# Differential attention layers: quads of heads turned on VectorE in 32x32 blocks instead of on TensorE, with the tail's slots and GpSimd's order rearranged

### What does this kernel compute?

```
def layer(xc, p):
    wq, wk, wv, rw, wo, bob, dw, g1, bn1, w1, bb1, w2, bb2 = p
    ...
    qs = (xc @ wq.T).reshape(B, S, H, 2, F)
    ks_ = (xc @ wk.T).reshape(B, S, H, 2, F)
    scores = jnp.einsum('bqhif,bkhif->ibhqk', qs, ks_) * F ** (-0.5)
    atts = jax.nn.softmax(scores, axis=-1)
    att = atts[0] - dw * atts[1]
    vs = (xc @ wv.T).reshape(B, S, H, D // H)
    o = jnp.einsum('bhqk,bkhe->bqhe', att, vs)
    o = o / jnp.sqrt(jnp.mean(o * o, axis=(-2, -1), keepdims=True) + RMS_EPS) * rw
    xa = (o.reshape(B, S, D) @ wo.T + bob) * (1.0 - dw)
    xc = xa + xc
    h = _layernorm(xc, g1, bn1)
    h = jax.nn.gelu(h @ w1.T + bb1, approximate=False)
    xc = h @ w2.T + bb2 + xc
```

### Which lines change?

The quad is turned by VectorE straight from PSUM (a transpose of each 32x32 block of the 128x512 tile), so that tokens lie on partitions in each block and each group has its own 32 partitions; GpSimd then scales by the inverse row sums, subtracts the halves and packs two results of 16 features into a block of 32, which a second VectorE transpose turns back to features on partitions. The order of groups in the weights is laid out for it. The sum of squares of a token is now spread over four partitions, and four small TensorE matmuls against a 0/1 matrix `sel` add it up. ScalarE's quad copies and all TensorE transposes of quads and of `o_tok` are gone. Slots of the rest of the tail, and GpSimd's order, are changed; the statistics are spread over two slots.

```diff
+QUAD_TURNS = (18, 32, 46, 60)
 SCALE = float(F) ** -0.5
 RMS_EPS = 1.1920929e-07
...
@@ -322,17 +327,19 @@
                 if kt == 0:
                     pe.wait_ge(o_copied, n_it * 4 + q)
                 for j in range(4):
-                    last = mm(o_ps[32 * j:32 * j + VW, :], v_ops[par][:, kt, (4 * q + j) // 2, :],
+                    last = mm(o_ps[32 * j:32 * j + VW, :], v_ops[par][:, kt, 4 * (q // 2) + j, :],
                               probs[:, s % 4, j, :], start=kt == 0, stop=kt == 3)
                 last.then_inc(pv_done, 1)
 
-            def turn_quad(it, q, free, value):
-
-                pe.wait_ge(o_copied, it * 4 + q + 1)
+            def sum_parts(itt, free, value):
+
+                pe.wait_ge(sq_done, itt + 1)
+                pe.wait_ge(const_ready, 5)
                 pe.wait_ge(free, count(value))
-                for a in range(QT):
-                    last = tr(work3[:, a, :], oT_raw[:, q % 2, a * P:(a + 1) * P], ident[:])
-                last.then_inc(oq_ready, 1)
+                for r in range(4):
+                    last = mm(work_ps[SQ * r:SQ * r + SQ, 0:QT], sel[:], partial[:].rearrange("p (a r) -> p r a", r=4)[:, r, :],
+                              start=True, stop=True)
+                last.then_inc(su_ready, 1)
 
             def values(iv, free, value):
...
@@ -355,13 +362,6 @@
                     pe.wait_ge(xt_done, ip + 1)
                 pe.wait_ge(free, count(value))
                 mm(work_ps[:], wqk[:, which, :], xT[:], start=True, stop=True).then_inc((q_ready, k_ready)[which], 1)
-
-            def turn_o(itt, free, value):
-                pe.wait_ge(o_done, itt + 1)
-                pe.wait_ge(free, count(value))
-                for a in range(QT):
-                    last = tr(work3[:, a, :], o_tok[:, a, :], ident[:])
-                last.then_inc(ot_ready, 1)
 
             def project_o(itt, w, free, value):
...
@@ -399,34 +399,26 @@
 
                 w = wt[1 - par]
                 if n in DOWN_SLOTS and tail_end:
-                    down(it - 2, wt[par], DOWN_SLOTS.index(n), v_done if maxima else oq_taken, it + 2 if maxima else 4 * it - 1)
+                    down(it - 2, wt[par], DOWN_SLOTS.index(n), v_done if maxima else u_in_done, it + 2 if maxima else HT * (it - 1))
                 if n == 15 and tail:
-                    turn_quad(it - 1, 3, x2_done if tail_end else v_done, it - 1 if tail_end else it + 2)
-                if n == 18 and projections:
-                    turn_x(it + 2, oq_taken if tail else v_done, 4 * it if tail else 2)
-                if n == 22 and tail:
-                    turn_o(it - 1, xt_done if projections else oq_taken, it + 3 if projections else 4 * it)
-                if n == 25 and projections:
-                    project(it + 2, 0, ot_done if tail else xt_done, it if tail else it + 3)
-                if n == 28 and tail:
-                    project_o(it - 1, w, q_out if projections else ot_done, it + 3 if projections else it)
-                if n == 33 and projections:
-                    project(it + 2, 1, x1_done if tail else q_out, it if tail else it + 3)
-                if n == 36:
-                    turn_quad(it, 0, k_out if projections else x1_done, it + 3 if projections else it)
-                if n == 39:
-                    turn_quad(it, 1, oq_taken, it * 4 + 1)
-                if n == 41 and tail:
-                    turn_h(it - 1, oq_taken, it * 4 + 2)
+                    sum_parts(it - 1, x2_done if tail_end else v_done, it - 1 if tail_end else it + 2)
+                if n == 17 and tail:
+                    project_o(it - 1, w, ms_done, it)
+                if n == 24 and projections:
+                    turn_x(it + 2, x1_done if tail else v_done, it if tail else 2)
+                if n == 27 and projections:
+                    project(it + 2, 0, xt_done, it + 3)
+                if n == 31 and projections:
+                    project(it + 2, 1, q_out, it + 3)
+                if n == 39 and tail:
+                    turn_h(it - 1, k_out if projections else x1_done, it + 3 if projections else it)
                 if n in UP_SLOTS and tail:
                     j = UP_SLOTS.index(n)
                     up(it - 1, w, j, u_in_done if j else ht_done, HT * (it - 1) + j if j else it)
-                if n == 57:
-                    turn_quad(it, 2, u_in_done if tail else oq_taken, HT * it if tail else it * 4 + 2)
                 if n == 59:
                     weigh_values(it, par, STEPS - 1)
                 if n == 61 and projections:
-                    values(it + 2, oq_taken, it * 4 + 3)
+                    values(it + 2, u_in_done if tail else k_out, HT * it if tail else it + 3)
 
             def item(it, par):
...
@@ -476,11 +467,6 @@
                     act.wait_ge(pv_done, count(it * STEPS + s - 3))
                 A(probs[:, s % 4, n % 4, :], st_ps[t % 3][:], ACT.Exp, scale=SCALE).then_inc(exp_done, 1)
 
-            def copy_quad(it, q):
-                act.wait_ge(pv_done, it * STEPS + 4 * (q + 1))
-                act.wait_ge(oq_ready, count(it * 4 + q - 1))
-                nc.scalar.copy(oT_raw[:, q % 2, :], o_ps[:]).then_inc(o_copied, 1)
-
             def keep_values(iv, par):
                 act.wait_ge(v_ready, iv + 1)
                 act.wait_ge(pv_done, count(STEPS * (iv - 1)))
@@ -502,7 +488,8 @@
             def scale_o(itt, w):
                 act.wait_ge(ot_ready, itt + 1)
                 act.wait_ge(t_loaded, 32 * (itt + 1))
-                A(oT[:], work_ps[:], ACT.Copy, scale=w[:, RW0:RW0 + 1]).then_inc(ot_done, 1)
+                act.wait_ge(wo_ready, itt)
+                A(oT[:], o_back[:], ACT.Copy, scale=w[:, RW0:RW0 + 1]).then_inc(ot_done, 1)
 
             def affine_h(itt, w):
...
@@ -524,21 +511,17 @@
                 w = wt[1 - par]
                 for m in range(TILES):
                     exps(it, m)
-                    if m in (19, 35, 51):
-                        copy_quad(it, m // 16 - 1)
                     if m == 0 and maxima and tail:
                         keep_values(it + 1, 1 - par)
-                    if m == 1 and tail:
-                        copy_quad(it - 1, 3)
-                    if m == issued(18) - 1 and projections:
+                    if m == issued(8) - 1 and tail:
+                        scale_o(it - 1, w)
+                    if m == issued(25) - 1 and projections:
                         copy_x(it + 2)
-                    if m == issued(22) - 1 and tail:
-                        scale_o(it - 1, w)
-                    if m == issued(26) - 1 and projections:
+                    if m == issued(28) - 1 and projections:
                         keep_projection(it + 2, 0)
-                    if m == issued(34) - 1 and projections:
+                    if m == issued(32) - 1 and projections:
                         keep_projection(it + 2, 1)
-                    if m == issued(41) - 1 and tail:
+                    if m == issued(40) - 1 and tail:
                         affine_h(it - 1, w)
                     for j, n in enumerate(UP_SLOTS):
...
@@ -581,22 +563,31 @@
                 dve.wait_ge(m_split, count(4 * (2 * (im - 1) + f) + 2))
                 V.transpose(mxT[:, f, :], mx[:, f, :]).then_inc(mxt_done, 1)
 
-            def normalise(it, q):
-
-                src = work_ps[:].rearrange("p (a j w) -> p a j w", a=QT, j=4)
-                dve.wait_ge(oq_ready, it * 4 + q + 1)
-                V.reciprocal(rz[:, q % 2, :, :], src[:, :, :, E]).then_inc(rz_done, 1)
-                dve.wait_ge(rz_done, it * 4 + q + 1)
-                if q == 0:
-                    dve.wait_ge(o_done, it)
-                dst = o_norm[:].rearrange("p (a q h) i e -> p a q (h i) e", a=QT, q=QUADS)[:, :, q]
-                V.tensor_tensor(dst, src[:, :, :, 0:E], rz[:, q % 2, :, :].unsqueeze(3).to_broadcast([P, QT, 4, E]),
-                                ALU.mult).then_inc(oq_taken, 1)
+            def turn_quad(it, q):
+
+                dve.wait_ge(pv_done, it * STEPS + 4 * (q + 1))
+                dve.wait_ge(mul_done, count(it * 4 + q - 1))
+                V.transpose(o_turn[:, q % 2].rearrange("p b w -> p (b w)"), o_ps[:]).then_inc(o_copied, 1)
+
+            def invert(it, q):
+                dve.wait_ge(o_copied, it * 4 + q + 1)
+                V.reciprocal(rz[:, q % 2, :], o_turn[:, q % 2, :, E]).then_inc(rz_done, 1)
+
+            def turn_back(itt):
+
+                dve.wait_ge(pk_done, 2 * itt + 2)
+                dve.wait_ge(ot_done, itt)
+                V.transpose(o_back[:], o_pack[:].rearrange("p b i e -> p (b i e)")).then_inc(ot_ready, 1)
 
             def sum_squares(itt):
                 dve.wait_ge(osq_done, itt + 1)
-                dve.wait_ge(ms_done, itt)
...
-                V.reduce_sum(sumsq[:], o_sq[:], AX.X).then_inc(sq_done, 1)
+                dve.wait_ge(su_ready, itt)
+                V.reduce_sum(partial[:], o_sq[:], AX.X).then_inc(sq_done, 1)
+
```

(175 more changed lines are left out.)

### Where does the old version spend its time?

One profiled execution on the slowest core, in us unless ns is written; L12 is line 12 of the kernel. 1 busy time (PEld: TensorE's weight loads), 2 busy tenths in 40 slices (PEclk: granted clock), 3 DMA queues, 4 the chain that ended last, 5 costly groups with the idle time before them and its releaser, 6 DMA issues. The chain is left out here.

```text
span 4389.1 us, 78304 instructions
## 1 busy us (share of the span) xinstructions
PE 4021.4 (92%) x24466; PEld 1442.0 (33%) x24466; DVE 3456.1 (79%) x7264; ACT 3326.7 (76%) x6031; POOL 1892.8 (43%) x2761
## 2 busy tenths in 40 slices
PE   4888869999999999999999999999999999999943
PEld 2333322333333333333333333333333333333323
DVE  3777748888888888888888888888888888888629
ACT  1676726888888888888888888888888888888833
POOL 7766322444444433343333333433333334334348
PEclk6887958999999999999999999999999999999965
DMA  4333122223222222222232223222222222222112
GB/s 119 96 87 98 57 84 73 91 91 92 92 91 90 90 90 91 90 91 92 92 92 92 92 91 92 92 92 91 92 91 92 91 92 91 90 90 90 52 56 67
DMA packets 393301, 386.63 MB, mean 88 GB/s; under 512 B 109431, under 2 KB 346527, under 8 KB 391175
## 3 DMA queue, kind: packets, MB, share of 16 engines
q1 hardware_dynamic: 386743, 369.03, 27.2%
q0 software_dynamic: 6144, 12.60, 1.1%
HBM read 234.80 MB, written 146.53 MB: 87 GB/s over the span
## 5 line engine op out<-in xcount | busy, mean ns | idle before, releaser
L576 DVE TENSOR_REDUCE mx<-s_ps 128x1 f32<-128x512 f32 x4096 | 2614.9, 683 | 584.3 <-PE s_ps L313 574.2
L477 ACT ACTIVATE probs<-st_ps 128x512 f32<-128x512 f32 x4096 | 2242.3, 604 | 612.1 <-PE st_ps L301 601.5
L313 PE MATMUL s_ps<-k_ops,q_ops 48*128 48x512 bf16 x4096 | 1296.7, 387 | 16.9 <-DMA k_ops<-scr_k 1.9
L301 PE MATMUL st_ps<-q_ops,k_ops 51*128 51x512 bf16 x4096 | 1204.7, 384 | 22.8 <-ACT probs L477 20.3
L325 PE MATMUL o_ps<-probs,v_ops 128*32 128x512 f32 x8192 | 1094.1, 606 | 0.0
L301 PEld LDWEIGHTS st_ps<-q_ops,k_ops 51*128 51x128 bf16 x4096 | 273.3, 94 | 1155.3 <-ACT probs L477 994.9
L716 POOL CAST m_parts<-mxT 128x32 bf16<-128x32 f32 x128 | 26.9, 210 | 1030.9 <-DVE mxT L582 1030.9
L313 PEld LDWEIGHTS s_ps<-k_ops,q_ops 48*128 48x128 bf16 x4096 | 311.2, 93 | 371.5 <-DVE mx L576 306.6
L746 POOL TENSOR_SCALAR o_neg<-o_norm,ndw 128x512 f32<-128x512 f32 x64 | 99.7, 1558 | 577.8 <-DVE o_norm L593 577.8
L385 PE MATMUL work_ps<-hT,wt 128*128 128x512 f32 x512 | 290.1, 649 | 30.4 <-ACT hT L509 27.7
L393 PE MATMUL work_ps<-wt,u 128*128 128x128 f32 x2048 | 297.7, 289 | 4.7 <-ACT u L520 4.7
(11 more groups left out here) (200 smaller groups left out, 4479.6 us busy)
## 6 DMA issues: line engine op xcount, KB each, us to landing
scr_q<-parts SPq DMA_DIRECT2D x384, 128.0 KB, 1.8
scr_k<-parts SPq DMA_DIRECT2D x384, 128.0 KB, 1.8
q_ops<-scr_q SPq DMA_DIRECT2D x512, 96.0 KB, 2.2
k_ops<-scr_k SPq DMA_DIRECT2D x512, 96.0 KB, 2.3
wt<-in_w_tail SPq DMA_DIRECT2D x64, 708.0 KB, 4.8
xs<-x_hist SPq DMA_DIRECT2D x64, 256.0 KB, 2.8
xt<-x_hist SPq DMA_DIRECT2D x64, 256.0 KB, 2.7
x_hist<-x SPq DMA_DIRECT2D x64, 256.0 KB, 2.1
```

Source lines behind the costliest of these rows:

```text
L301: mm(st_ps[t % 3][:], k_ops[par][rows, g // 2, kt * P:(kt + 1) * P], q_ops[par][rows, g // 2, :], start=True, stop=True).then_inc(st_ready, 1)
L313: mm(s_ps[t % 3][:], q_ops[par][rows, g // 2, qt * P:(qt + 1) * P], k_ops[par][rows, g // 2, :], start=True, stop=True).then_inc(s_ready, 1)
L477: A(probs[:, s % 4, n % 4, :], st_ps[t % 3][:], ACT.Exp, scale=SCALE).then_inc(exp_done, 1)
L576: V.reduce_max(mx[:, f, c:c + 1], s_ps[t % 3][:], AX.X).then_inc(s_taken, 1)
```

### What were the times without the change?

| | before |
|---|---|
| time, median of 3 (lowest to highest) | 4391.9 us (4384.26 to 4408.08) |
| the profiled execution: its time, its span | 4390.89 us, 4389.1 us |
| busy over the span: TensorE matmul, VectorE, ScalarE, GpSimd | 92%, 79%, 76%, 43% |
| mean granted TensorE clock of the profiled execution | 0.94 |

### What was predicted before the run?

TensorE was taken to set the pace at 54.9 us an item, VectorE following. Of 3.2 - 0.4 = 2.8 us an item saved, three quarters, 2.1 us, over 64 items give 135 us: 4392 - 135, about 4255 us, between 4180 and 4335.

### What happened to the run time?

Slower: a run takes 8.9% more time than it did.

| | before | after |
|---|---|---|
| time, median of 4 (lowest to highest) | 4395.42 us (4384.26 to 4408.08) | 4790.58 us (4783.8 to 4795.47) |
| ratio to before, 95% interval | 1 | 1.0891 (1.0874 to 1.0909) |
| span of the profiled execution | 4389.1 us | 4784.4 us |
| mean granted TensorE clock | 0.94 | 0.898 |

The account below looks back on a forecast made before the run.

Parts of the forecast that it names:

- 20 transposes, 3.2 us an item, leave TensorE: On TensorE in the layers: 20 transposes an item removed, 3.2 us; eight short matmul instructions added, estimated 0.4 us.
- 2.8 were forecast: On TensorE in the layers: 2.8 us an item should come off, with 3.2 us removed and 0.4 us added.
- a VectorE transpose of a quad's 128x512 tile costs 0.68 us: On VectorE: each of five new 128x512 transposes costs what the maximum over the same PSUM tile does, 0.68 us.
- the 1.7 us forecast: On VectorE: loses 2.7 us an item, gains 4.4 us, net 1.7 us more, and still has slack.
- The strongest way to be slower: On VectorE: 3.2 us a turn makes its item 60 us against TensorE's 54.9, ending near 4720 us; chance of slower 0.07.
- The step that failed: On GpSimd: it gets more pieces but is busy only 40%; last quad to output projection has some twenty slots.
- VectorE's crowding between slots 16 and 32: VectorE nearly co-limits there, turns, residual and statistics crowding between maxima; of 2.8 us an item, three quarters count.
- three quarters, 2.1 us an item: Of the 2.8 us an item off TensorE, 2.1 us is seen, over 64 items: 135 us.

### Why was the prediction wrong?

The main cause of the loss is one small transfer. GpSimd's new order put a normalisation, the second quad's scaling and the maxima's split ahead of the splits of queries and keys. SyncE sends the next item's softmax maxima behind the staging of those (their copy to memory and back into operand rows), and so TensorE stood still for that transfer at the start of every item, 4.5 us on average, and ran on at half clock (a granted clock of 0.50). Sending the maxima ahead of the staging, with all work unchanged, brought 4790.58 us down to 4467.88, 323 of the 395 us lost. Sending them later in the kernel before, without any of the new work, took it from 4396.76 to 4668.31 us.

Point by point:

- That 20 transposes, 3.2 us an item, leave TensorE and 0.4 us come in. The direction is shown: its busy time fell from 980 us of each 1000 with a 55.1 us item to 918 of 1000 with a 56.3 us item (maxima sent first), so from 54.0 to 51.7 us, 2.3 us less where 2.8 were forecast; what makes up the 0.5 stays open. The four small matmuls against the 0/1 matrix `sel` that came in took 11.8 us over 48 items, 0.25 us an item.
- That a VectorE transpose of a quad's 128x512 tile costs 0.68 us. It took 0.71 us, and VectorE's busy time rose from 45.9 to 47.2 us an item (before, and with the maxima sent first), near the 1.7 us forecast. The strongest way to be slower was put there, 3.2 us a turn and 4720 us in all; it was near the measured time by chance, and not the cause.
- The step that failed: that GpSimd gets more pieces but is busy only 40%, and that the chain from the last quad to the output projection has some twenty slots. That chain was the wrong one. The tight chain ran from GpSimd's split of the keys through SyncE's order to slot 0 of the next item. It had an estimated 1 us of slack and got 5.1 us later, and GpSimd's busy share says nothing of it. The forecast put GpSimd's new order at nothing and didn't price SyncE at all. With only 3.5 us of GpSimd's work moved behind the splits, and SyncE's order as it was, the kernel took 4543.21 us in place of 4790.58.
- That a quarter of the saving is lost to VectorE's crowding between slots 16 and 32, and three quarters, 2.1 us an item, are kept. All of it and 1.1 us more were lost, even without the stall (4467.88 us against 4396.76). It wasn't the amount of VectorE's work: two groups of its instructions moved one or two slots earlier, with the same work, took the kernel from 4467.88 to 4358.21 us. TensorE's order is fixed, and it stood 0.9 us an item for each of two results of VectorE (the quad's tile read out, the residual sum) that came too late for the new slots; the three rotating score tiles did not bridge that.
- With the maxima sent first and both groups of VectorE's instructions earlier, the change is worth 0.6 us an item (4398.79 to 4358.21 us over 64), not 2.1. TensorE still idles 42 us of each 1000 there, against 20 before, nearly all of it in waits for ScalarE's exponentials (27) and VectorE's maxima (14). That these set the pace in slots from which TensorE's work was taken is argued from those waits, not tested. The granted clock, 1.00 in the steady stretch before, is 0.99 there: it fell to about half in a dozen short stretches between 1000 and 4000 us, though none of its matmuls waited longer than 0.6 us. What that costs was not tested.

### What carries over to other kernels?

When an engine's order is changed, follow every queue that feeds on it, the DMA issuer's too: look for what stands behind it in program order, and how much slack its last arrival has, even where the page shows no wait. A wait of 0.2 us in 2800 can mean ample slack or a single microsecond of it; the start of the consumer against the landing tells which. Work taken off the busiest in-order engine pays only if the results it waits for also come earlier: ask for each slot what its first instruction waits for.

### What did the hardware show that I had not expected?

VectorE's 32x32 transposes of a 128x512 fp32 tile took 706 ns from PSUM and 702 ns from SBUF, against 202 ns for 128x32. By these the cost is an estimated 1 ns a column ((706 - 202) / 480) on top of a fixed 0.17 us, so that the small tile's is mostly the fixed part.

Six 128 KB stores issued by SyncE took 2.77 us of its queue at the median, before the change and after it, but sometimes far more: 4.36 us in the item shown above, which made its chain 1.6 us later. What lengthens them stays open. It isn't that they follow six others: with the maxima sent first, six issued 0.4 us behind six others (at 2022.15 us) took 2.77 us.

The half clock cost less than the stall ahead of it. From slot 61 to slot 12 of the next item it took 20.23 us around the stall shown above, against 12.76 us in an item with the maxima sent first, while the rest of the two items agrees within 0.01 us. Of the difference of 7.5 us the stall is 5.5, which leaves 1.9 us for about 9 us at half clock. On average, removing a 4.5 us stall and the half clock behind it gave back 5.0 us an item; in the kernel before, with the transfer delayed, a 3.1 us stall cost 4.2 us.
